# LSTM steps with the batch on partitions, a transpose on VectorE, and fillers in the gate bank

## The chip, the cores and the metric

One core of one Trainium2 chip runs the whole kernel. The metric is the device time of one launch in microseconds. The engines are called PE (TensorE; PEld is its weight load), DVE (VectorE), ACT (ScalarE), POOL (GpSimd) and SP (SyncE, which issues most transfers).

## The reference

A two-layer decoder on x of 16 sequences, 512 positions, 256 channels, in float32. Layer 0 is a gated linear scan, an attention over 64 context keys with 16 heads, and a dense map. Layer 1 has an LSTM of 20 units, whose states give a place and a width for each position; a weight that falls off with the distance from that place mixes the earlier positions. Then come a second attention and a mixture of 8 experts. The part that the change touches, cut:

```
xg = einsum('bsd,gd->bsg', x, W_ih) + b_ih + b_hh        # 16 x 512 x 80
def step(carry, xg_t):
    h, c = carry                                          # 16 x 20 each
    i, f, gg, o = split(xg_t + h @ W_hh.T, 4, axis=-1)
    c = sigmoid(f) * c + sigmoid(i) * tanh(gg)
    h = sigmoid(o) * tanh(c)
    return (h, c), h
```

The 512 steps depend on each other. Every sigmoid is taken as a tanh of half its argument, so one function serves all gates; the halves are folded into wcat.

## The kernel before

The positions are cut into four chunks of 128, the sequences into four groups of four. A unit is one group in one chunk. The program has seven stages. In stages 0 and 1 both lanes do layer-0 units of chunks 0 and 1. In stages 2, 3 and 4 lane 1 does layer-1 units of chunks 0, 1 and 2, while lane 0 does layer-0 units of chunks 2 and 3 in stages 2 and 3, and expert tiles take its place in stage 4. Stage 5 has the layer-1 units of the last chunk on both lanes beside experts, stage 6 the rest of the experts. The LSTM of chunk c runs in stage c+1: 128 steps a stage, in stages 1 to 4, 64 to a body in stage 1 (two bodies) and 32 to a body after that (four bodies a stage). The first body of stages 2 to 5 also holds the "rows" steps, which turn the LSTM states of a chunk into places and widths.

All engines run in an order fixed ahead. `planned_at` takes the steps of all streams with a cost for each (the numbers in `lstm_steps`, `attention_steps` and so on), places them one after another by a list rule (LSTM steps have the highest rank) and gives each engine its order; `planned` tries several paces for the LSTM gates and keeps the shortest plan. Gaps of PE in the plan are filled with matmuls of a constant ("warm", L950), which write to a spare bank, px, and which nobody reads. Engines wait for each other by semaphores only, and each engine takes its queue in order.

One LSTM step before: `slots[:, s]` holds, on partitions, the input part of the gates (0 to 79), ones, and the last h (96 to 115), with the batch along the free axis. PE loads wcat (128x128) as weights and streams 16 columns (L942), so that the four gates come out on partitions 0, 32, 64 and 96 of the bank pg. ACT takes the tanh of three gates to SBUF (L1109) and of the fourth to PSUM (L1110). DVE makes ukept (L1641), uin (L1643) and the cell (L1645), ACT its tanh (L1113), and DVE writes h straight to the next slot (L1649). Each eighth step also copies eight states to R (L1653), and POOL brings the inputs of eight steps (L1677).

In an attention, unit u has scores (L909), maxima, exponentials (L1161), in layer 1 a sum and a factor on POOL (L1719), transposes to `t_bank` (L923), an eviction (L1169), the product with the values (L933) and the normalisation (L1410). `one_bank` says that this product goes to `t_bank` as well; the transposes of unit u+1 then wait for the normalisation of unit u.

Of the kernel before, what the change touches and what calls it, by code (L numbers as in the profile page):

```python
# [318 lines left out]
def lstm_steps(count):  # L319

    steps = [("pool", "slots", k, 0.55, [("gates", 8 * k - 13)]) for k in range(count // 8)]
    for s in range(count):
        steps += [("pe", "gates", s, 0.34, [("state", s - 1), ("slots", s // 8)]), ("act", "tanh", s, 0.37, [("gates", s)]),
                  ("dve", "cell", s, 0.5, [("tanh", s)]), ("act", "tcell", s, 0.15, [("cell", s)]),
                  ("dve", "state", s, 0.17 if s % 8 < 7 else 0.6, [("tcell", s)])]
    return steps
# [22 lines left out]
def planned_at(stage, rows, spread, window):  # L349
# [3 lines left out]
    if stage < 2:  # L353
        streams[1] = layer0_steps()
    elif stage <= NC_:
        streams[1] = layer1_steps(stage - 2, rows, True)
    elif stage == NC_ + 1:
        streams[1] = layer1_steps(NC_ - 1, rows, True)
        streams[0] = layer1_steps(NC_ - 1, False, True, behind=1)
# [60 lines left out]
    for who, *key in order:  # L420
        key = tuple(key)
        if who == "pe":
            gap = start[key] - last
            if gap > IDLE and stage in WARM and (not rows or last > end[1, "wturn", 0]):
                kept += [("pe", 3, "warm", i) for i in range(int(gap * FILL / 0.22))]
            last = end[key]
        kept.append((who, *key))
# [68 lines left out]
def decoder_program(nc, a, out):  # L496
    ctx = ExitStack()
    with ctx:
# [6 lines left out]
        def sem(name):  # L505
            return ctx.enter_context(nc.semaphore(name))
# [34 lines left out]
        wih = sb("wih", [P, NH, 96])  # L541
        wcat = sb("wcat", [P, P])
        wms = sb("wms", [P, P])
# [14 lines left out]
        slots = sb("slots", [P, STEPS + 2, B])  # L558
        gates = sb("gates", [96, B])
        uin = sb("uin", [64, B])  # L560
        carry = sb("carry", [P, NH, B])
# [54 lines left out]
        pg = ps("pg", [P, NT])  # L616
        gate_in, cell = pg[0:PE_, 32:32 + B], pg[32:32 + PE_, 64:64 + B]
        ukept, tcell = pg[32:32 + PE_, 96:96 + B], pg[64:64 + PE_, 128:128 + B]
        pairs = [p0[:, 0:2 * NT], p1[:, 0:2 * NT]]
# [209 lines left out]
        def _(pe):  # L829
# [263 lines left out]
        def _(act):  # L1093
# [161 lines left out]
        def _(dve):  # L1255
# [570 lines left out]
```

## Time and profile before

| | us |
|---|---|
| median of 3 runs | 2635.24 (2631.95 to 2643.71) |
| profiled execution, whole | 2631.95 |
| its span | 2629.8 |
| PE busy in the span | 2302.6 (88%) |
| DVE busy | 1578.0 (60%) |
| ACT busy | 1425.8 (54%) |
| POOL busy | 1046.3 (40%) |
| stage 0 ends, stage 1 begins | 359 |
| stages 2, 3, 4, 5 begin | 695, 1275, 1823, 2244 |

PE's share includes the fillers. The mean granted clock of PE is 0.95 of 2.4 GHz; a stretch is at 1.2 or at 2.4 GHz, and a value between them is a mean. The chain that ended last is spread over all engines (PE 37%, no visible cause 24%, DVE 16%, POOL 12%, ACT 5%), and no line has more than 7% of it.

### The profile page before, as it was taken

The page shows a single profiled execution, that of the slowest core. Times are in us where ns is not written, and L with a number is a line of the kernel's source. Part 1 is how long each engine was busy: PE and PEld are TensorE (multiplying, and loading weights), DVE is VectorE, ACT ScalarE, POOL GpSimd, SP SyncE. Part 2 cuts the span into 40 slices and gives each one's busy share as a digit, 9 for nine tenths or more (in the row PEclk, how much of TensorE's full clock was granted, in tenths as well). Part 3 has the DMA queues.
Part 4 walks back from the last instruction along what each step waited for, and adds up shares of the span by engine and source line. Part 5 has one row for each costly group of instructions (what it writes and reads, how often), then busy time and mean ns, then how long its engine had stood idle before and what let it go on. Part 6 is the DMA issues. An engine that isn't in the chain of part 4 may idle for free.

```text
span 2629.8 us, 42733 instructions
## 1 busy us (share of the span) xinstructions
PE 2302.6 (88%) x11585; PEld 1499.8 (57%) x11585; DVE 1578.0 (60%) x5494; ACT 1425.8 (54%) x5145; POOL 1046.3 (40%) x1124
## 2 busy tenths in 40 slices
PE   5799999999899898989898989798888878697887
PEld 2365655656556564747465655556655546566664
DVE  4456477676665766666576767676645646364541
ACT  1263646658464554737474747464655646465632
POOL 0223241232233433333334343433555545487665
PEclk9899999999899999989899999998999999798989
DMA  4302020100302011111203030302353243353323
GB/s 161 99 11 64 14 62 1 51 9 1 94 9 70 17 53 35 46 49 30 48 17 94 1 95 0 86 16 81 103 126 97 78 121 90 112 163 98 92 62 105
DMA packets 203923, 168.32 MB, mean 64 GB/s; under 512 B 56847, under 2 KB 196717, under 8 KB 203452
## 3 DMA queue, kind: packets, MB, share of 16 engines
q1 hardware_dynamic: 189372, 140.73, 18.6%
q0 software_dynamic: 14336, 25.28, 3.3%
q8 instruction: 67, 1.10, 0.2%
q14 instruction: 148, 1.21, 0.2%
HBM read 125.11 MB, written 53.40 MB: 68 GB/s over the span
## 4 chain that ended last, share of the span: by engine, by line
PE 37%; issue 24%; DVE 16%; POOL 12%; ACT 5%; SPq 3%; DMA 2%; POOLq 0%; DVEq 0%; another core or an unknown queue 0%; ACTq 0%
PE p L970 7%; PE p L950 4%; PE p L873 4%; PE p L933 3%; PE p L909 3%; POOL l_scratch L1719 3%; PE p L867 3%; PE p L884 2%; PE pg L942 2%; PE p L923 2%; DVE l_xnat L1450 2%; POOL l_kbd L1712 2%; POOL l_xres L1665 2%; DVE ln_stats L1348 1%; PE p L1023 1%
## 5 line engine op out<-in xcount | busy, mean ns | idle before, releaser
L1161 ACT ACTIVATE l_scratch<-p,l_mx 128x64 f32<-128x64 f32 x2048 | 483.4, 323 | 30.8 <-DVE l_mx L1395 20.2
L950 PE MATMUL p<-warm 128*128 128x512 bf16 x1802 | 476.1, 394 | 1.2 <-DVE l_sums L1343 1.2
L1712 POOL TENSOR_TENSOR l_kbd<-l_kg,headmask 128x512 f32<-128x512 f32 x256 | 264.1, 1044 | 385.0 <-PE p L909 289.6
L942 PEld LDWEIGHTS pg<-slots,wcat 128*128 128x128 f32 x1024 | 174.7, 197 | 287.6 <-DVE slots L1649 218.6
L1697 POOL TENSOR_TENSOR ln_rstd<-ln_ve,neghalf 128x4 f32<-128x4 f32 x96 | 98.2, 1022 | 547.2 <-DVE ln_ve L1357 545.1
L942 PE MATMUL pg<-slots,wcat 128*128 128x16 f32 x1024 | 180.9, 252 | 125.7 <-DVE slots L1649 105.0
L933 PEld LDWEIGHTS p<-l_vg,l_scratch 128*128 128x128 f32 x2048 | 254.4, 193 | 62.3 <-ACT l_scratch L1169 37.7
L950 PEld LDWEIGHTS p<-warm 128*128 128x128 bf16 x1802 | 185.4, 107 | 173.5 <-issue 40.0
L933 PE MATMUL p<-l_vg,l_scratch 128*128 128x34 f32 x2048 | 264.0, 276 | 6.8 <-ACT l_scratch L1169 4.5
L909 PE MATMUL p<-l_kbd,l_qT 128*128 128x512 f32 x512 | 265.4, 600 | 0.6 <-POOL l_kbd L1712 0.5
L1719 POOL TENSOR_TENSOR l_scratch<-l_scratch,gp 128x512 f32<-128x512 f32 x128 | 162.5, 1270 | 221.3 <-DVE l_sums L1400 219.8
L1395 DVE TENSOR_REDUCE l_mx<-p 128x8 f32<-128x512 f32 x256 | 176.2, 690 | 93.9 <-PE p L909 86.8
L1641 DVE SCALAR_TENSOR_TENSOR pg<-gates,pg 20x16 f32<-20x16 f32 x512 | 89.8, 175 | 214.0 <-ACT gates L1109 194.1
L1109 ACT ACTIVATE gates<-pg 96x16 f32<-96x16 f32 x512 | 92.0, 180 | 219.9 <-PE pg L942 208.3
L867 PE MATMUL p<-ident,l_xnat 128*128 128x128 f32 x1024 | 158.4, 291 | 40.1 <-ACT l_xnat L1126 36.6
L1169 ACT ACTIVATE l_scratch<-p 128x512 f32<-128x512 f32 x256 | 153.6, 600 | 52.7 <-PE p L923 44.8
L1113 ACT ACTIVATE pg<-pg 20x16 f32<-20x16 f32 x512 | 77.3, 151 | 191.0 <-DVE pg L1645 179.5
L923 PE MATMUL p<-ident,l_scratch 128*128 128x128 f32 x1024 | 159.0, 282 | 22.7 <-DVE l_xnat L1410 16.8
L867 PEld LDWEIGHTS p<-ident,l_xnat 128*128 128x128 f32 x1024 | 124.6, 151 | 85.6 <-ACT l_xnat L1126 65.1
L1126 ACT ACTIVATE l_xnat<-l_xres,ln_shift,ln_rstd 128x256 f32<-128x256 f32 x160 | 87.1, 592 | 154.9 <-DVE ln_shift L1373 153.7
L923 PEld LDWEIGHTS p<-ident,l_scratch 128*128 128x128 f32 x1024 | 120.8, 148 | 81.2 <-issue 40.5
L1649 DVE SCALAR_TENSOR_TENSOR slots<-gates,pg 20x16 f32<-20x16 f32 x528 | 88.8, 171 | 104.8 <-ACT pg L1113 93.0
(281 smaller groups left out, 4381.7 us busy)
## 6 DMA issues: line engine op xcount, KB each, us to landing
xln<-xln_dram SPq DMA_DIRECT2D x40, 512.0 KB, 4.7
l_vg<-v_dram SPq DMA_DIRECT2D x32, 544.0 KB
x_dram<-l_xres SPq DMA_DIRECT2D x32, 512.0 KB, 4.2
l_kg<-k_dram SPq DMA_DIRECT2D x32, 256.0 KB
xln_dram<-l_xnat SPq DMA_DIRECT2D x16, 512.0 KB, 3.0
l_xres<-x_dram SPq DMA_DIRECT2D x16, 512.0 KB
x_dram<-l_xnat SPq DMA_DIRECT2D x16, 512.0 KB
xin<-in_x SPq DMA_DIRECT2D x12, 512.0 KB, 3.8
```

Of the source, the lines that this page charges most:

```text
L867: i = pe.transpose(banks[l][m][:, b * P:(b + 1) * P], src[:, b, m * P:(m + 1) * P], ident[:, :])
L909: pe.matmul(banks[l][j], w.qT[:, j, b * P:(b + 1) * P], w.kbd[b % 2][:, j, :, :].rearrange("p a k -> p (a k)"), start=False, stop=True).th ...
L923: i = pe.transpose(t_bank[l][:, p * P:(p + 1) * P], src, ident[:, :])
L933: i = pe.matmul(o_of(l, layer, c)[:, q * VW:(q + 1) * VW], w.exT[:, j, p, :], w.vg[:, b, q * VW:(q + 1) * VW], start=True, stop=True)
L942: pe.matmul(pg[:, 0:B], wcat[:, :], slots[:, s % STEPS, :], start=True, stop=True).then_inc(l_pe, 1)
L950: pe.matmul(banks[1][0] if layer > NC_ else px, warm[:, 0:P], warm[:, :], start=True, stop=True)
L970: i = pe.matmul(bank, w[:, k, half * P:(half + 1) * P], tiles[lane].xT[:, k, :], start=(k == 0), stop=(k == NH - 1))
L1161: i = act.activation(w.ex[b % 2][:, NE * j + h, :], banks[lane][j][:, h * SK:(h + 1) * SK], ACT.Exp, scale=-1.0, bias=w.mx[:, u % 4, h:h + 1])
L1169: act.activation(w.exT[:, i_ % 2, :, :], t_bank[lane].rearrange("p (a t) -> p a t", a=4), ACT.Identity).then_inc(t.exT, 1)
L1395: dve.tensor_reduce(w.mx[:, u % 4, :], banks[l][j].rearrange("p (a k) -> p a k", a=NE), AX_X, ALU.min).then_inc(t.top, 1)
L1712: pool.tensor_tensor(w.kbd[b % 2][:, j, :, :], w.kg[:, j, b:b + 1, :].broadcast_to([P, NE, SK]), headmask[:, :].rearrange("p (a o) -> p a ...
L1719: pool.tensor_tensor(ex, ex, gp[lane][:, b:b + 1, :].broadcast_to([P, NE, SK]), ALU.mult).then_inc(t.gated, 1)
```

## The change

The batch of a step now lies on partitions. PE loads the slot (128x16) as weights and streams wcat (80 columns), so all gates of a sequence stand side by side in one row. ACT takes one tanh of 16x80 to SBUF. Both inputs of uin now come from `gates` in SBUF. The new h goes to `hnew`, DVE waits for itself and transposes that 32x32 block into the slots. The cost that the plan takes for ACT's tanh and DVE's state are changed. In layer 1, except for the last chunk, the attention's product goes to px instead of `t_bank`. The fillers of stages 1 to 4 have 64 weight columns and write to partitions 64 to 127 of pg, and stages 2 to 4 may have them before the first `wturn` too.

```diff
-        steps += [("pe", "gates", s, 0.34, [("state", s - 1), ("slots", s // 8)]), ("act", "tanh", s, 0.37, [("gates", s)]),
+        steps += [("pe", "gates", s, 0.34, [("state", s - 1), ("slots", s // 8)]), ("act", "tanh", s, 0.23, [("gates", s)]),
                   ("dve", "cell", s, 0.5, [("tanh", s)]), ("act", "tcell", s, 0.15, [("cell", s)]),
-                  ("dve", "state", s, 0.17 if s % 8 < 7 else 0.6, [("tcell", s)])]
+                  ("dve", "state", s, 0.4 if s % 8 < 7 else 0.75, [("tcell", s)])]
...
-        streams[1] = layer1_steps(stage - 2, rows, True)
+        streams[1] = layer1_steps(stage - 2, rows, False)
...
-            if gap > IDLE and stage in WARM and (not rows or last > end[1, "wturn", 0]):
+            if gap > IDLE and stage in WARM and (stage <= NC_ or not rows or last > end[1, "wturn", 0]):
...
-        wcat = sb("wcat", [P, P])
+        wcat = sb("wcat", [P, 80])
...
-        gates = sb("gates", [96, B])
-        uin = sb("uin", [64, B])
+        gates = sb("gates", [B, 4 * PE_])
+        uin = sb("uin", [B, PE_])
+        hnew = sb("hnew", [32, 32])
...
-        gate_in, cell = pg[0:PE_, 32:32 + B], pg[32:32 + PE_, 64:64 + B]
-        ukept, tcell = pg[32:32 + PE_, 96:96 + B], pg[64:64 + PE_, 128:128 + B]
+        cell, ukept, tcell = (pg[0:B, j * P:j * P + PE_] for j in range(1, 4))
...
-        one_bank = lambda l, layer, c: True
+        one_bank = lambda l, layer, c: l == 0 or (layer == 1 and c == NC_ - 1)
...
-                pe.matmul(pg[:, 0:B], wcat[:, :], slots[:, s % STEPS, :], start=True, stop=True).then_inc(l_pe, 1)
+                pe.matmul(pg[0:B, 0:80], slots[:, s % STEPS, :], wcat[:, :], start=True, stop=True).then_inc(l_pe, 1)
...
-                    pe.matmul(banks[1][0] if layer > NC_ else px, warm[:, 0:P], warm[:, :], start=True, stop=True)
+                    if layer == NC_ + 1:
+                        pe.matmul(px, warm[:, 0:P], warm[:, :], start=True, stop=True)
+                    elif 1 <= layer <= NC_:
+                        pe.matmul(pg[64:128, :], warm[:, 0:64], warm[:, :], start=True, stop=True)
+                    else:
+                        pe.matmul(banks[1][0] if layer else pg[:, :], warm[:, 0:P], warm[:, :], start=True, stop=True)
...
-                    act.activation(gates[:, :], pg[0:96, 0:B], ACT.Tanh).then_inc(l_tanh, 1)
-                    act.activation(gate_in, pg[96:96 + PE_, 0:B], ACT.Tanh).then_inc(l_tanh, 1)
+                    act.activation(gates[:, 0:80], pg[0:B, 0:80], ACT.Tanh).then_inc(l_tanh, 1)
...
-            dve.memset(slots[96:128, 0:2, :], 0.0).then_inc(l_t, 1)
+            dve.transpose(slots[96:128, 0:2, :].rearrange("p s b -> p (s b)"), hnew[:, :]).then_inc(l_t, 1)
...
-                    dve.scalar_tensor_tensor(ukept, gates[32:32 + PE_, :], 1.0, cell, ALU.add, ALU.mult)
-                    dve.wait_ge(l_tanh, 2 * k + 2)
-                    dve.scalar_tensor_tensor(uin[32:32 + PE_, :], gates[0:PE_, :], 1.0, gate_in, ALU.add, ALU.mult).then_inc(l_u, 1)
+                    dve.scalar_tensor_tensor(uin[:, :], gates[:, 0:20], 1.0, gates[:, 60:80], ALU.add, ALU.mult)
+                    dve.scalar_tensor_tensor(ukept[:, :], gates[:, 20:40], 1.0, cell[:, :], ALU.add, ALU.mult).then_inc(l_u, 1)
                     dve.wait_ge(l_u, k + 2)
-                    dve.scalar_tensor_tensor(cell, ukept, 0.5, uin[32:32 + PE_, :], ALU.mult, ALU.add).then_inc(l_c, 1)
+                    dve.scalar_tensor_tensor(cell[:, :], ukept[:, :], 0.5, uin[:, :], ALU.mult, ALU.add).then_inc(l_c, 1)
                     return
                 dve.wait_ge(l_tc, k + 1)
-                for to in [0] * (s % STEPS == STEPS - 1) + [s % STEPS + 1]:
-                    i = dve.scalar_tensor_tensor(slots[96:96 + PE_, to, :], gates[64:64 + PE_, :], 1.0, tcell, ALU.add, ALU.mult)
-                i.then_inc(l_t, 1)
+                dve.scalar_tensor_tensor(hnew[0:B, 0:PE_], gates[:, 40:60], 1.0, tcell[:, :], ALU.add,
+                                         ALU.mult).then_inc(l_h, 1)
+                dve.wait_ge(l_h, k + 1)
+                if s % STEPS == STEPS - 1:
+
+                    dve.transpose(slots[96:128, 0:2, :].rearrange("p s b -> p (s b)"), hnew[:, :])
+                dve.transpose(slots[96:128, s % STEPS + 1:s % STEPS + 3, :].rearrange("p s b -> p (s b)"), hnew[:, :]).then_inc(l_t, 1)
```

The rest of the diff loads wcat without gaps between the gates, scales its columns 0 to 59 by 0.25 and 60 to 79 by 0.5, and clears hnew.

## Rows read from the trace of the kernel before

**Rows 1.** Windows, stages 1 to 4: length, busy us by engine, clock.

```profile
359.00:695.00 336.00, 319.27 (x1551) 196.30 (x1552) 238.67 (x953) 207.19 (x796) 87.05 (x79) 1.00 0.10 31
695.00:1275.00 580.00, 521.65 (x2574) 335.61 (x2574) 370.51 (x1276) 322.05 (x1207) 203.24 (x184) 0.94 0.15 40
1275.00:1823.00 548.00, 488.64 (x2457) 322.82 (x2456) 375.30 (x1270) 330.89 (x1211) 201.87 (x184) 0.95 0.17 48
1823.00:2244.00 421.00, 349.06 (x1903) 235.05 (x1902) 242.41 (x949) 230.29 (x922) 219.32 (x280) 0.94 0.35 98
```

**Rows 2.** The same windows for the filler matmuls (L950) alone, their sum.

```profile
sum 1885.00, PE 383.27 PEld 148.72; mean PE 95.82 PEld 37.18
```

**Rows 3.** Timeline of one LSTM step: start, us, engine, line.

```profile
2022.13 0.30 PEld L942 LDWEIGHTS pg<-slots,wcat 128*128 128x128 f32 x2 [0.22 <-issue]
...
2022.57 0.18 ACT L1109 ACTIVATE gates<-pg 96x16 f32<-96x16 f32 x1 [0.69 <-issue]
...
2022.78 0.15 ACT L1110 ACTIVATE pg<-pg 20x16 f32<-20x16 f32 x1
2022.79 0.17 DVE L1641 SCALAR_TENSOR_TENSOR pg<-gates,pg 20x16 f32<-20x16 f32 x1 [0.70 <-issue]
2022.97 0.16 DVE L1643 SCALAR_TENSOR_TENSOR uin<-gates,pg 20x16 f32<-20x16 f32 x1
2023.17 0.18 DVE L1645 SCALAR_TENSOR_TENSOR pg<-pg,uin 20x16 f32<-20x16 f32 x1
2023.38 0.15 ACT L1113 ACTIVATE pg<-pg 20x16 f32<-20x16 f32 x1 [0.45 <-DVE pg L1645]
2023.56 0.17 DVE L1649 SCALAR_TENSOR_TENSOR slots<-gates,pg 20x16 f32<-20x16 f32 x1 [0.22 <-ACT pg L1113]
2023.79 0.30 PEld L942 LDWEIGHTS pg<-slots,wcat 128*128 128x128 f32 x2 [0.44 <-issue]
```

**Rows 4.** L942 in stage 1, 2 with 3, 4: idle, times.

```profile
L942 PE MATMUL pg<-slots,wcat x256: 179/263/283, 359.0 to 690.3; 128*128 128x16 f32 x128
...
  DVE slots L1649: 63.5, 106
...
  DVE slots L1649: 206.5, 183
...
  DVE slots L1649: 53.6, 65
```

**Rows 5.** Lines near the new operations: least, median, most ns; a mean.

```profile
L1342 DVE MEMSET slots<- x1: 85/85/85, 82.8 to 82.8; 32x32 f32 x1
...
L1653 DVE TENSOR_SCALAR R<-slots x64: 271/275/2001, 383.3 to 2240.7; 32x128 f32 x36, 32x128 f32<-32x128 f32 x28
...
L1000 PEld LDWEIGHTS p<-ident,decay x4: 89/114/137, 712.5 to 2255.7; 128*16 128x16 f32 x4
...
L1244 ACT ACTIVATE xh<-p 128x128 f32<-128x128 f32 x56 | 15.6, 278 | 31.0 <-PE p L1080 21.8 <-remote 5.0 <-issue 3.4
```

**Rows 6.** Small DVE operations (least, median, most), then one of POOL.

```profile
L1643 DVE SCALAR_TENSOR_TENSOR uin<-gates,pg x512: 159/160/162, 360.0 to 2238.9; 20x16 f32<-20x16 f32 x171
...
L1362 DVE TENSOR_TENSOR ln_tmp<-ln_rstd x16: 147/1002/1636, 98.7 to 1694.4; 128x4 f32<-128x4 f32 x16
...
L1373 DVE SCALAR_TENSOR_TENSOR ln_shift<-ln_mv,ln_rstd x80: 129/164/3232, 144.6 to 2536.0; 128x4 f32<-128x4 f32 x80
...
L1712 POOL TENSOR_TENSOR l_kbd<-l_kg,headmask 128x512 f32<-128x512 f32 x256 | 264.1, 1044 | 385.0 <-PE p L909 289.6 <-DMA mask<-in_mask 95.2
```

**Rows 7.** A window of a stage 3 body with both attentions.

```profile
1480.00:1522.00 42.00, 40.56 (x269) 30.95 (x268) 30.30 (x110) 38.42 (x164) 16.30 (x12) 1.00 0.05 15
```

**Rows 8.** L923 in stages 2 and 3, idle ahead of it.

```profile
  DVE l_xnat L1410: 6.7, 17
```

**Rows 9.** First 40 us of stage 2; then L858 (64 columns).

```profile
695.00:735.00 40.00, 29.69 (x108) 18.25 (x107) 25.41 (x75) 18.18 (x67) 16.13 (x17) 0.74 0.08 25
...
55.00:70.00 15.00, 13.09 (x117) 7.54 (x116) 1.00 0.49 174
```

More of the change, by code:

```diff
@@ L641, in decoder_program @@
         po = [Position(lane, sb, sem) for lane in range(2)]
-        l_in, l_pe, l_tanh, l_u, l_c, l_tc, l_t, l_out = (
-            sem(n) for n in ("l_in", "l_pe", "l_tanh", "l_u", "l_c", "l_tc", "l_t", "l_out"))
+        l_in, l_pe, l_tanh, l_u, l_c, l_tc, l_h, l_t, l_out = (
+            sem(n) for n in ("l_in", "l_pe", "l_tanh", "l_u", "l_c", "l_tc", "l_h", "l_t", "l_out"))
         z_pe, z_exp, z_land, z_small = (sem(n) for n in ("z_pe", "z_exp", "z_land", "z_small"))
@@ L683, in decoder_program @@
         ]
-        by_gate = lambda w: w.rearrange("p (q w) -> p q w", w=32)[:, :, 0:PE_]
         late_loads = [
-            (by_gate(wcat[0:80, :]), a["c_gatesel"].rearrange("p (q w) -> p q w", w=PE_)),
-            (by_gate(wcat[96:116, :]), a["W_hh"].rearrange("p (q w) -> p q w", w=PE_)),
+            (wcat[0:80, :], a["c_gatesel"]), (wcat[96:116, :], a["W_hh"]),
             (wms[80:81, :], a["b_mu_sig"]), (wms[96:116, :], a["W_mu_sig"]),
@@ L1108, in act_lstm @@
                     act.wait_ge(l_pe, k + s + 1)
-                    act.activation(gates[:, :], pg[0:96, 0:B], ACT.Tanh).then_inc(l_tanh, 1)
-                    act.activation(gate_in, pg[96:96 + PE_, 0:B], ACT.Tanh).then_inc(l_tanh, 1)
+                    act.activation(gates[:, 0:80], pg[0:B, 0:80], ACT.Tanh).then_inc(l_tanh, 1)
                 else:
                     act.wait_ge(l_c, k + s + 1)
-                    act.activation(tcell, cell, ACT.Tanh, scale=0.5).then_inc(l_tc, 1)
+                    act.activation(tcell[:, :], cell[:, :], ACT.Tanh, scale=0.5).then_inc(l_tc, 1)
             def act_step(lane, layer, family, i_, c, g, n, m):
@@ L1268, in _ @@
                 dve.memset(t, 0.0)
+            dve.memset(hnew[:, :], 0.0)
             dve.memset(slots[:, :, :], 0.0)
@@ L1291, in _ @@
             dve.tensor_scalar(biasQ[1][:, :], biasQ[1][:, :], -0.25, None, ALU.mult)
-            dve.tensor_scalar(wcat[96:128, 0:96], wcat[96:128, 0:96], 0.25, None, ALU.mult)
-            dve.tensor_scalar(wcat[96:128, 96:128], wcat[96:128, 96:128], 0.5, None, ALU.mult)
+            dve.tensor_scalar(wcat[96:128, 0:60], wcat[96:128, 0:60], 0.25, None, ALU.mult)
+            dve.tensor_scalar(wcat[96:128, 60:80], wcat[96:128, 60:80], 0.5, None, ALU.mult)
             dve.tensor_scalar(wms[96:128, :], wms[96:128, :], 0.5, None, ALU.mult)
@@ L1635, in dve_lstm @@
                 if family == "cell":
-                    dve.wait_ge(l_tanh, 2 * k + 1)
+                    dve.wait_ge(l_tanh, k + 1)
                     if isinstance(k, int) and k == 0:
-                        dve.memset(cell, 0.0).then_inc(l_u, 1)
+                        dve.memset(cell[:, :], 0.0).then_inc(l_u, 1)
                         dve.wait_ge(l_u, 1)
-                    dve.scalar_tensor_tensor(ukept, gates[32:32 + PE_, :], 1.0, cell, ALU.add, ALU.mult)
-                    dve.wait_ge(l_tanh, 2 * k + 2)
-                    dve.scalar_tensor_tensor(uin[32:32 + PE_, :], gates[0:PE_, :], 1.0, gate_in, ALU.add, ALU.mult).then_inc(l_u, 1)
+                    dve.scalar_tensor_tensor(uin[:, :], gates[:, 0:20], 1.0, gates[:, 60:80], ALU.add, ALU.mult)
+                    dve.scalar_tensor_tensor(ukept[:, :], gates[:, 20:40], 1.0, cell[:, :], ALU.add, ALU.mult).then_inc(l_u, 1)
                     dve.wait_ge(l_u, k + 2)
-                    dve.scalar_tensor_tensor(cell, ukept, 0.5, uin[32:32 + PE_, :], ALU.mult, ALU.add).then_inc(l_c, 1)
+                    dve.scalar_tensor_tensor(cell[:, :], ukept[:, :], 0.5, uin[:, :], ALU.mult, ALU.add).then_inc(l_c, 1)
                     return
                 dve.wait_ge(l_tc, k + 1)
-                for to in [0] * (s % STEPS == STEPS - 1) + [s % STEPS + 1]:
-                    i = dve.scalar_tensor_tensor(slots[96:96 + PE_, to, :], gates[64:64 + PE_, :], 1.0, tcell, ALU.add, ALU.mult)
-                i.then_inc(l_t, 1)
+                dve.scalar_tensor_tensor(hnew[0:B, 0:PE_], gates[:, 40:60], 1.0, tcell[:, :], ALU.add,
[4 more added lines that the diff above has]
+                dve.transpose(slots[96:128, s % STEPS + 1:s % STEPS + 3, :].rearrange("p s b -> p (s b)"), hnew[:, :]).then_inc(l_t, 1)
                 if s % 8 == 7:
```

## The prediction

> **What bounds the kernel now.** I read the windows by stage first. LSTM steps (L942, then the tanh, cell and state operations) run only in stages 1 to 4, from 359 to 2244 us [rows 1]; stage 0 ahead and stages 5 and 6 behind hold none, and their plans don't change, so 745 of the 2630 us stay as they are. In none of the four is an engine full: TensorE (PE) shows 83 to 95%, but 383 us of its time in stages 1 to 4 are planned filler matmuls [rows 2]; without them it is at 69% of the 1885 us. VectorE (DVE) is at 65%, ScalarE (ACT) at 58%. What sets the time is waiting in orders fixed ahead: four queues, two lanes and a recurrence whose steps are threaded one by one through all of it.
>
> Then one undisturbed step in order of time [rows 3]: weights 0.30 and the matmul's tail to 0.44 with its hop, tanh of three gates 0.18, tanh of the fourth 0.15, three DVE operations of 0.17, 0.16 and 0.18, tanh 0.15, the state 0.17, each with a hop of 0.03 to 0.06. From one weight load to the next it takes 1.66 us. Stage 1 is 336 us for 128 steps, 2.63 a step: the mean is above the bare chain because the operations stand behind other lanes' work in the queues.
>
> Last the waits: the reader is to see that PE stood idle ahead of its gate matmul until the state of the last step was there in 106 of 128 steps of stage 1, in 183 of 256 in stages 2 and 3, in 65 of 128 in stage 4 [rows 4], 354 of 512, for 324 us in sum, 0.9 a time. Each wait also holds the other lanes' matmuls queued behind L942. So the length of a step is paid in many places.
>
> **The change, part by part, on the chain of a step.**
> - *Matmul.* Now 16 weight columns and 80 moving ones instead of 128 and 16. A weight load of 16 columns took 0.09 to 0.14 at stage starts, where the clock is low [rows 5], against 0.15 here at the full one. Over two passes that saves 0.15 at most; five times the moving columns may cost 0.04. I take -0.05.
> - *Tanh.* One instruction of 16x80 instead of two. 16 elements from PSUM took 0.18 [rows 3], 128 took 0.28 [rows 5]; 80 lie at 0.24. The chain was 0.18+0.03+0.15=0.36, so -0.12, on ACT's queue too.
> - *Cell.* The product with the kept cell (0.17) ran beside the second tanh; now both products stand behind the one tanh: +0.18 with its gap.
> - *State.* The product (0.17) stays, then a wait of DVE on itself and a 32x32 transpose. The trace has no transpose. From below, a 32x32 memset, 0.085; from above, a 32x128 copy, 0.275 [rows 5]. Two 32-wide passes, in and out, bring it near the copy, so 0.20; with the gap +0.24. Behind it on DVE stand the other lanes' reductions and norms, later by as much.
> - Sum +0.25 a step (ends +0.03 and +0.41). The transpose into slot 0 every 32nd step replaces the second product there: nothing.
>
> The Trainium skill, "VectorE: DVE Perf Modes" (The three transpose paths), gives 311 ns for a 128x128 bf16 transpose on VectorE; no run here shows it. With it the step would be 0.11 longer.
>
> *A lock with GpSimd.* The three LSTM products of before read one operand from PSUM each, and in 512 steps the one that makes uin never left 159 to 162 ns [rows 6]. Small DVE operations with two SBUF inputs are not so steady: L1362 has 147 ns at least, 1002 in the median and 1636 at most, L1373 129, 164 and 3232; the long ones are about one GpSimd instruction longer, such as L1712's 1044 ns. After the change uin reads both inputs from gates, in SBUF. GpSimd is busy 26% of stage 1 and 36% of stages 2 and 3 [rows 1]; an instruction that is met has on average half its 1.04 us left, so 0.14 to 0.19 a step if every meeting blocks. The transpose has one SBUF input as L1653 has, which was once at 2001 ns; that goes into the upper end. Nothing is the lower end, as L1373's median is near its minimum. I take 0.10. So a step grows by 0.35.
>
> The Trainium skill, "SBUF — State Buffer" (Who interferes with whom), says that a DVE instruction with two SBUF inputs contends with a GpSimd one that reads SBUF, and one with at most one such input doesn't. The rows agree. Without the rule and its lock the sum below would be 23 us lower.
>
> *What of it is on the path.* In stage 1 the steps run from its first microsecond to five before its last (359.0 to 690.3, [rows 4]); there I count each of the 106 waiting steps whole: 37 us. In stages 2 to 4 there are 32 steps to a body of some 140 us instead of 64 to 168, and a late step can push a filler or work with slack, so I count half: 183x0.35/2=32 and 65x0.35/2=11. Together +80.
>
> *What it gives back.* ACT: where both lanes take exponentials ACT is busy 38.4 of 42 us [rows 7]. I count such a stretch in each of the 8 bodies of stages 2 and 3, with some 10 steps in it (42 us at 1128/256=4.4 a step), times 0.12: 10, and with stage 4 12 us (ends 0, and 61 if ACT decided in all 512). Bank: with the output of the layer-1 attention in px, a transpose of the next unit no longer waits for the normalisation. PE waited 6.7 us for it in stages 2 and 3, 17 times [rows 8], both lanes together: 4 (ends 0 and 7). Clock: the first 40 us of stage 2 have PE at 0.74, which is 21 us at 1.2 GHz and the rest at 2.4, and 29.7 us busy [rows 9]. Fillers are now planned there too. If 10 of the busy microseconds lie in the slow half, 5 are stretch, and as PE is idle a quarter of the time there, half of that is felt: 2.5 a stage, 7 for three (ends 0 and 15). Fillers have 64 columns now; the 64-column matmuls of the start ran at clock 1.00 [rows 9]. They go to partitions 64 to 127 of the gates' bank and wait for nothing: no cost taken. The loads of wcat and the memsets are ahead of all this, some hundred ns.
>
> *The order.* Every order of stages 1 to 4 is computed anew from the costs 0.23, 0.40 and 0.75. What that alone is worth can be seen: stage 3 has more work than stage 2 (a second history chunk in lane 1), yet takes 548 us against 580 [rows 1]. So plus or minus 30 us, centred on nothing, until a mechanism says which.
>
> Sum: +80-12-4-7=+57. The profiled execution took 2631.95 us for a span of 2629.8; with it 2689. It lies 3.3 below the median of the three runs shown, 2635.24, which with the sum gives 2692. Measurement can tell about 0.5%, 13 us.
>
> **Rivals.**
> 1. *Forecast*: about 230 of the 354 steps count. 2692, own range 2660 to 2725. Chance 0.45.
> 2. *Every waiting step counts*: DVE takes its queue in order and is busy 239 of stage 1's 336 us already, to which 128x0.34=43 come, so nothing is absorbed: 354x0.35=124, less 23: 2736. For it: PE waits of 0.9 us a time. Against it: 383 us of fillers. 0.15.
> 3. *The narrow fillers don't keep the clock up*: with all of stages 1 to 4 as at the stage starts (0.74 instead of 0.95), 1295 us of real PE work would stretch by 28%, 363 us, a quarter of it felt: +90 on top, 2780. Against it the 64-column matmuls at 1.00. 0.05.
> 4. *Stages 2 to 4 absorb it*: only stage 1 pays, with a lock of 0.05: 106x0.30=32, less 23: 2644, no difference. For it: the fillers that a late step can replace, and only half as many steps to a body. Against it: 183 waits in stages 2 and 3. 0.18.
> 5. *Faster, by the new order*: knowing the true state time, the plan puts filler or other work where PE now waits in stages 2 and 3, and stage 2 comes down to stage 3's time: -32, and stages 2 to 4 pay nothing: +37-23-32=-18, 2617. It decides once order and gifts, 55 us, outweigh the steps, which is under 157 counting steps. 0.17.
>
> So slower 0.65, same 0.18, faster 0.17. The range goes from 2625 (most of rival 4, part of 5) to 2750 (rival 2 and the transpose at its upper end).
>
> **What would show each step.** Gate tanh at 0.24, 512 instead of 1024; a transpose at 0.20, 528 of them; uin's maximum far above its median if the lock is real; shortest step 1.9 instead of 1.66; stage 1 near 373 us, stages 2 and 3 together near 1128+20, stage 4 near 430, the rest unchanged; PE's granted clock in the first 40 us of stages 2 to 4 above 0.9. The prediction is wrong if stages 2 to 4 together don't grow, or if the fill leaves the clock low.

## The result, and the profile after

The kernel after takes 2718.16 us in the median of four runs (2716.49 to 2726.72), the one before, run beside it, 2633.59. The ratio is 1.0324, with a 95% interval of 1.0284 to 1.0364: slower by 85 us (forecast +57, to 2692, with a range of 2625 to 2750). All ratios below are to the kernel before on the same chip; one per cent is 26 us. Those of the experiments have intervals of plus or minus 0.2 to 0.6 points, 5 to 15 us, so a difference between two of them is known to some 15 us. In us they are turned by 2635.

The same windows as in [rows 1], with the bounds of the kernel after (length, busy us of PE, PEld, DVE, ACT, POOL, granted clock, DMA share, GB/s), and stages 5 and 6 in a last one:

```profile
359.00:733.00 374.00, 346.57 (x1567) 186.94 (x1567) 261.78 (x1083) 176.40 (x668) 89.91 (x84) 0.97 0.10 29
733.00:1315.00 582.00, 539.69 (x2580) 317.01 (x2579) 382.42 (x1409) 287.06 (x1077) 201.97 (x180) 0.95 0.14 39
1315.00:1878.00 563.00, 519.67 (x2492) 310.50 (x2492) 396.38 (x1396) 295.76 (x1083) 202.86 (x185) 0.95 0.16 47
1878.00:2333.00 455.00, 400.90 (x1930) 235.12 (x1930) 274.34 (x1071) 201.94 (x792) 216.91 (x276) 0.89 0.32 90
2333.00:2718.00 385.00, 313.23 (x1621) 219.27 (x1620) 166.57 (x477) 187.77 (x592) 254.31 (x332) 0.90 0.38 108
```

Stage 1 grew by 37 us (forecast 373 us, measured 372 to 374 by where one cuts), stages 2 and 3 by 3 and 15, stage 4 by 37; stages 5 and 6 kept their length within 4. DVE is busy 88 us longer in the four windows. ACT is busy 129 us shorter; the LSTM's own tanh instructions, 1024 now and 1536 before, make up 60 of that by their durations (186.9 us against 246.6). So the time rose although ACT had less to do: its busy sum doesn't set it. The clock in stages 1 to 3 is 0.97, 0.95 and 0.95, against 1.00, 0.94 and 0.95 of [rows 1]. In stage 4 it fell from 0.94 to 0.89.

One undisturbed step, as in [rows 3] (start, us, engine, line):

```profile
686.35 0.11 PEld L940 LDWEIGHTS pg<-wcat,slots 128*16 128x16 f32 x2 [0.43 <-DVE slots L1656]
686.35 0.31 PE L940 MATMUL pg<-wcat,slots 128*16 128x80 f32 x2
...
686.70 0.23 ACT L1112 ACTIVATE gates<-pg 16x80 f32<-16x80 f32 x1 [0.56 <-PE pg L940]
...
686.96 0.17 DVE L1644 SCALAR_TENSOR_TENSOR uin<-gates 16x20 f32<-16x20 f32 x1 [0.66 <-ACT gates L1112]
687.06 0.16 DVE L1645 SCALAR_TENSOR_TENSOR pg<-gates,pg 16x20 f32<-16x20 f32 x1
687.25 0.17 DVE L1647 SCALAR_TENSOR_TENSOR pg<-pg,uin 16x20 f32<-16x20 f32 x1
...
687.46 0.14 ACT L1115 ACTIVATE pg<-pg 16x20 f32<-16x20 f32 x1
...
687.63 0.16 DVE L1650 SCALAR_TENSOR_TENSOR hnew<-gates,pg 16x20 f32<-16x20 f32 x1 [0.20 <-ACT pg L1115]
687.83 0.20 DVE L1656 STREAM_TRANSPOSE slots<-hnew 32x32 f32<-32x32 f32 x1
688.09 0.11 PEld L940 LDWEIGHTS pg<-wcat,slots 128*16 128x16 f32 x2 [0.17 <-DVE slots L1656]
```

From load to load it takes 1.74 us against 1.66. The bare chain has grown by 0.08, not by 0.25. But most steps aren't bare. The lines of the step over the whole trace (least, median, most ns):

```profile
L940 PE MATMUL pg<-wcat,slots x1024: 229/242/341, 359.4 to 2326.9; 128*16 128x80 f32 x171
...
L1112 ACT ACTIVATE gates<-pg x512: 209/226/227, 359.7 to 2327.2; 16x80 f32<-16x80 f32 x171
...
L1644 DVE SCALAR_TENSOR_TENSOR uin<-gates x512: 115/167/4564, 360.1 to 2327.4; 16x20 f32<-16x20 f32 x171
...
L1656 DVE STREAM_TRANSPOSE slots<-hnew x512: 160/204/207, 363.2 to 2328.4; 32x32 f32<-32x32 f32 x171
```

The third row is the one to see. In [rows 6] uin never left 159 to 162 ns; now it has 167 in the median and up to 4564. The page's group of that line (busy us, mean ns, idle before) gives the size:

```profile
L1644 DVE SCALAR_TENSOR_TENSOR uin<-gates 16x20 f32<-16x20 f32 x512 | 202.5, 395 | 206.9 <-ACT gates L1112 192.0
```

That is 202.5 less 512x0.167, 117 us above the median, in 118 of 512 instructions of over 0.3 us. What it stands in can be read from the timeline around one of the longest (start, us):

```profile
2154.71 0.23 ACT L1112 ACTIVATE gates<-pg 16x80 f32<-16x80 f32 x1 [0.38 <-PE pg L940]
...
2154.93 1.04 POOL L1718 TENSOR_TENSOR l_kbd<-l_kg,headmask 128x512 f32<-128x512 f32 x1
2154.97 4.56 DVE L1644 SCALAR_TENSOR_TENSOR uin<-gates 16x20 f32<-16x20 f32 x1
...
2155.93 1.26 POOL L1725 TENSOR_TENSOR l_scratch<-l_scratch,gp 128x512 f32<-128x512 f32 x1
...
2157.16 2.33 POOL L1671 TENSOR_TENSOR l_xres<-l_xres,rowO 128x1024 f32<-128x1024 f32 x1
2159.46 0.16 DVE L1645 SCALAR_TENSOR_TENSOR pg<-gates,pg 16x20 f32<-16x20 f32 x1
...
2159.75 0.69 DVE L1398 TENSOR_REDUCE l_mx<-p 128x8 f32<-128x512 f32 x1
2159.86 0.14 ACT L1115 ACTIVATE pg<-pg 16x20 f32<-16x20 f32 x1 [4.14 <-DVE pg L1647]
...
2160.48 0.39 PE L905 MATMUL p<-l_neg,same 128*128 128x512 bf16 x1 [3.75 <-ACT l_scratch L1163]
```

uin starts 0.04 us behind L1718 on GpSimd and ends at 2159.53, as the third of three wide GpSimd instructions, which follow each other without a gap, ends at 2159.49. All of DVE's queue is held, ACT behind it for 4.14 us and PE for 3.75. Such a hold of a DVE instruction by GpSimd's work is what is called the lock below. It shows in the ends too: each of the 118 long uin ends 27 to 40 ns behind the end of a GpSimd instruction (L1725, L1718 or L1671 in 114 of them), whether it took 0.3 us or 4.56. Of the 512 uin, 63 start while L1725 is under way (58 of them take over 0.2 us), 46 during L1718 (43) and 17 during L1671 (17); eleven start during L1703, a power on 128x4 elements that takes 1.02 us, and none of those is over 0.19. One of the eleven:

```profile
1505.53 1.01 POOL L1703 TENSOR_TENSOR ln_rstd<-ln_ve,neghalf 128x4 f32<-128x4 f32 x1 [0.19 <-DVE ln_ve L1360]
...
1505.99 0.16 DVE L1644 SCALAR_TENSOR_TENSOR uin<-gates 16x20 f32<-16x20 f32 x1
```

The waits on the other hand became fewer. PE's idle time ahead of the gate matmul, for stages 1, 2, 3 and 4 as in [rows 4] (us, times):

```profile
  DVE slots L1656: 76.0, 80
...
  DVE slots L1656: 56.9, 43
...
  DVE slots L1656: 97.2, 99
...
  DVE slots L1656: 51.7, 55
```

277 times and 282 us, where [rows 4] have 354 and 324. And the first 40 us of stages 2 and 3 and the first 37 of stage 4, where fillers are now planned:

```profile
733.00:773.00 40.00, 38.59 (x141) 19.68 (x140) 28.13 (x111) 16.10 (x57) 16.28 (x14) 0.85 0.10 27
1315.00:1355.00 40.00, 36.49 (x146) 18.87 (x147) 24.94 (x89) 18.73 (x58) 16.25 (x17) 0.91 0.14 37
1878.00:1915.00 37.00, 28.50 (x138) 16.50 (x138) 20.87 (x79) 12.32 (x43) 11.09 (x15) 0.82 0.29 85
```

In stage 2 that is clock 0.85 for the 0.74 of [rows 9].

### The profile page after: what moved, and what is told of

Read it like the earlier page. It is cut to its first block and busy times, and to the rows that moved or that the text cites. A ratio compares the mean times of both kernels' runs of the same rounds, so it can differ in the third digit from the quotient of the medians.

```text
span 2717.9 us, 42457 instructions
## 1 busy us (share of the span) xinstructions
PE 2429.8 (89%) x11677; PEld 1457.4 (54%) x11677; DVE 1666.4 (61%) x6007; ACT 1296.7 (48%) x4633; POOL 1047.2 (39%) x1124
## 5 line engine op out<-in xcount | busy, mean ns | idle before, releaser
L1163 ACT ACTIVATE l_scratch<-p,l_mx 128x64 f32<-128x64 f32 x2048 | 465.1, 306 | 29.6 <-DVE l_mx L1398 27.5
L951 PE MATMUL pg<-warm 128*64 128x512 bf16 x1528 | 424.7, 411 | 0.0
L1718 POOL TENSOR_TENSOR l_kbd<-l_kg,headmask 128x512 f32<-128x512 f32 x256 | 265.1, 1046 | 384.8 <-PE p L907 289.0
L1703 POOL TENSOR_TENSOR ln_rstd<-ln_ve,neghalf 128x4 f32<-128x4 f32 x96 | 98.2, 1023 | 628.7 <-DVE ln_ve L1360 627.2
L1644 DVE SCALAR_TENSOR_TENSOR uin<-gates 16x20 f32<-16x20 f32 x512 | 202.5, 395 | 206.9 <-ACT gates L1112 192.0
L931 PEld LDWEIGHTS p<-l_vg,l_scratch 128*128 128x128 f32 x2048 | 265.5, 200 | 60.5 <-issue 28.8
L1112 ACT ACTIVATE gates<-pg 16x80 f32<-16x80 f32 x512 | 113.2, 221 | 355.1 <-PE pg L940 343.4
L951 PEld LDWEIGHTS pg<-warm 128*64 128x64 bf16 x1528 | 154.5, 115 | 186.5 <-issue 82.2
L940 PE MATMUL pg<-wcat,slots 128*16 128x80 f32 x1024 | 165.1, 244 | 96.7 <-DVE slots L1656 85.0
L1725 POOL TENSOR_TENSOR l_scratch<-l_scratch,gp 128x512 f32<-128x512 f32 x128 | 162.1, 1267 | 229.8 <-DVE l_sums L1403 228.9
L940 PEld LDWEIGHTS pg<-wcat,slots 128*16 128x16 f32 x1024 | 57.4, 95 | 332.4 <-DVE slots L1656 196.8
L1115 ACT ACTIVATE pg<-pg 16x20 f32<-16x20 f32 x512 | 73.7, 144 | 273.2 <-DVE pg L1647 265.4
L1146 ACT ACTIVATE l_xT<-p 128x512 f32<-128x512 f32 x192 | 106.6, 590 | 58.4 <-PE p L865 57.8
```

The source lines that it names most:

```text
L931: i = pe.matmul(o_of(l, layer, c)[:, q * VW:(q + 1) * VW], w.exT[:, j, p, :], w.vg[:, b, q * VW:(q + 1) * VW], start=True, stop=True)
L940: pe.matmul(pg[0:B, 0:80], slots[:, s % STEPS, :], wcat[:, :], start=True, stop=True).then_inc(l_pe, 1)
L951: pe.matmul(pg[64:128, :], warm[:, 0:64], warm[:, :], start=True, stop=True)
L1163: i = act.activation(w.ex[b % 2][:, NE * j + h, :], banks[lane][j][:, h * SK:(h + 1) * SK], ACT.Exp, scale=-1.0, bias=w.mx[:, u % 4, h:h + 1])
L1644: dve.scalar_tensor_tensor(uin[:, :], gates[:, 0:20], 1.0, gates[:, 60:80], ALU.add, ALU.mult)
L1718: pool.tensor_tensor(w.kbd[b % 2][:, j, :, :], w.kg[:, j, b:b + 1, :].broadcast_to([P, NE, SK]), headmask[:, :].rearrange("p (a o) -> p a ...
```

## The experiments

The theory after the result: what costs is uin, whose two inputs now both lie in SBUF, while GpSimd works there too. The rivals: the longer chain by itself (transpose and second product); the new order; the bank and the fillers. First one kernel without uin's second SBUF input, and one that gives the kernel before such an input.

**e1_no_lock** is after with one operand changed:

```
-  dve.scalar_tensor_tensor(uin[:, :], gates[:, 0:20], 1.0, gates[:, 60:80], ALU.add, ALU.mult)
+  dve.scalar_tensor_tensor(uin[:, :], gates[:, 0:20], 1.0, cell[:, :], ALU.add, ALU.mult)
```

It leaves the fourth gate out of the cell; the instructions, orders and sizes are the same.

> The changed kernel, but uin multiplies the gate with the cell (in PSUM) instead of the fourth gate (in SBUF): the same number and order of instructions, one SBUF input less; it leaves the fourth gate out of the recurrence. In the changed kernel uin took 395 ns in the mean against 167 in the median, 117 us above 512 medians. Theory A, the lock with GpSimd is most of the loss: uin stays under 200 ns at most and the time falls by 50 to 80 us, to 2640 to 2670. Theory B, the longer chain and what it does to the fixed order are most of it: the time falls by under 25 us, to 2695 or more. My prediction's split (lock 0.10 of 0.35 a step) would give back 23.

2619.59 us, 0.9917 (0.9883 to 0.9951). uin is steady again:

```profile
L1644 DVE SCALAR_TENSOR_TENSOR uin<-gates,pg x512: 110/161/165, 361.5 to 2222.8; 16x20 f32<-16x20 f32 x171
```

So the lock costs 1.0324 less 0.9917, 107 us, which is more than the 50 to 80 expected, and all the rest of the change, the transpose included, makes the kernel faster by 22. With the same fillers the clock of stages 1 to 4 is 0.99, 0.97, 0.98 and 0.93 here.

**e2_before_lock** is before with the fourth tanh written to SBUF; nothing else:

```
+  gate_in = sb("gate_in", [PE_, B])[:, :]
-  gate_in, cell = pg[0:PE_, 32:32 + B], pg[32:32 + PE_, 64:64 + B]
+  cell = pg[32:32 + PE_, 64:64 + B]
```

> The kernel before, but the fourth tanh goes to SBUF instead of PSUM, so that uin has two SBUF inputs; nothing else changed, the order the same. Theory A: uin's mean goes from 160 to about 390 ns with a maximum over 3000, and the time rises by 40 to 80 us, to 2675 to 2715. Theory B: it rises by under 20 us, since the waits fall beside other work.

2718.68 us, 1.0276 (1.0224 to 1.0328), +73 us.

```profile
L1644 DVE SCALAR_TENSOR_TENSOR uin<-gates,gate_in x512: 164/165/3190, 361.4 to 2326.2; 20x16 f32<-20x16 f32 x171
```

The mean is 345 ns, 92 us above the median in sum. One operand in SBUF is enough to make the kernel before almost as slow as the kernel after.

**e3_before_longer_state** lengthens the chain alone: before with the state product made twice, the first time to a tile that nobody reads, and DVE's wait for it.

```
+  dve.scalar_tensor_tensor(hkept, gates[64:64 + PE_, :], 1.0, tcell, ALU.add, ALU.mult).then_inc(l_h, 1)
+  dve.wait_ge(l_h, k + 1)
```

> The kernel before with a second, dependent product of 0.17 us and a wait of DVE on itself ahead of the state: each step 0.205 us longer, no lock, same order. It prices a longer chain. Counting as in the prediction (230 steps) +47 us, 2681; every waiting step (354) +73, 2707; if other work covers it, under +15.

2690.46 us, 1.019 (1.0132 to 1.0247), +50 us. The step grew by 0.205 (0.17 and its gap), so 50/0.205=244 steps paid it (170 to 317 over the interval). The forecast had 230.

**e4_layout_only** is after with the bank and the fillers as before; the gate's new layout and the new costs stay.

```
-  streams[1] = layer1_steps(stage - 2, rows, False)
+  streams[1] = layer1_steps(stage - 2, rows, True)
-  if gap > IDLE and stage in WARM and (stage <= NC_ or not rows or last > end[1, "wturn", 0]):
+  if gap > IDLE and stage in WARM and (not rows or last > end[1, "wturn", 0]):
-  one_bank = lambda l, layer, c: l == 0 or (layer == 1 and c == NC_ - 1)
+  one_bank = lambda l, layer, c: True
-  pe.matmul(pg[64:128, :], warm[:, 0:64], warm[:, :], start=True, stop=True)
+  pe.matmul(px, warm[:, 0:P], warm[:, :], start=True, stop=True)
...
```

The cut line puts the fillers of stage 0 back to px as well.

> The changed kernel with the attention's product back in t_bank, the fillers 128 columns wide in px and none of them at the stage starts: only the LSTM's layout and its costs in the plan are left of the change. The prediction has bank and fillers as a gain of 11 us, so 2729. Rival: the wider use of fillers costs time (they are waited for), and this is 10 to 30 us faster than the changed kernel, 2690 to 2708.

2677.44 us, 1.0134 (1.0092 to 1.0177), +35: the bank and the fillers, forecast at -11, cost 50 us (interval 35 to 65), more than either expectation had.

```profile
L1644 DVE SCALAR_TENSOR_TENSOR uin<-gates x512: 115/168/4565, 361.0 to 2277.0; 16x20 f32<-16x20 f32 x171
```

Here the mean is 370 ns, 103 us above the median in sum, against 117 in after.

**e7_layout_no_lock** is e4 with e1's operand (the fourth gate left out), to see whether they do so by themselves.

> The layout alone (attention's product in t_bank, wide fillers in px, none at the stage starts), and uin with the cell as its second input as in e1, which leaves the fourth gate out. It completes a square: lock or none, bank and fillers changed or not. If the lock costs the same in both, 98 us, this is at 2677-98=2580; if bank and fillers only hurt because of where they put uin against GpSimd's work, it is no faster than e1, about 2620, and the lock costs some 57 us here.

2612.37 us, 0.9905 (0.987 to 0.994). The lock is worth 60 us in this layout, and without the lock the bank and the fillers cost nothing that can be told (0.9917 against 0.9905). Their 50 us exist only beside the lock.

**e8_fillers_only** is after with the bank alone put back (`one_bank` true, `layer1_steps(stage - 2, rows, True)`); the new fillers stay.

> The changed kernel with the attention's product back in t_bank; the fillers stay narrow, in pg, and at the stage starts too. Theory C, the bank change is what cost 41 us between e4 and the changed kernel: 2677 to 2685. Theory D, the fillers cost it: 2710 or more.

2695.8 us, 1.0211 (1.0168 to 1.0253). It falls between: beside the lock, the bank costs 30 us (1.0324 less 1.0211) and the fillers 20, each known to some 15.

**e9_no_start_fill** is after without the fillers at the stage starts:

```
-  if gap > IDLE and stage in WARM and (stage <= NC_ or not rows or last > end[1, "wturn", 0]):
+  if gap > IDLE and stage in WARM and (not rows or last > end[1, "wturn", 0]):
```

> The changed kernel without fillers ahead of the first wturn in stages 2 to 4. The prediction has them as a gain of 7 us: 2725. Theory D, they are in the way of work there: 2700 or less.

2743.9 us, 1.0407 (1.0374 to 1.044): without them 22 us more, where both expectations had a smaller effect or a gain. The first 40 us of stages 2, 3 and 4 fall back to the clock of before:

```profile
733.00:773.00 40.00, 31.18 (x104) 17.75 (x105) 25.08 (x104) 14.63 (x53) 13.50 (x13) 0.70 0.10 27
1320.00:1360.00 40.00, 29.76 (x110) 15.77 (x109) 21.79 (x77) 16.83 (x53) 16.17 (x17) 0.74 0.20 40
1886.00:1926.00 40.00, 24.87 (x116) 16.25 (x115) 22.07 (x86) 13.39 (x45) 12.15 (x16) 0.70 0.33 97
```

But in the profiled executions stages 1 to 4 grew by 12 us only, and stages 5 and 6, in whose order nothing was changed, by 20 (402.7 against 382.2). The one of e9 took 2754 us, 10 more than its median, so a part of the 20 may be this execution's alone.

**e5_before_new_costs** is before with the new costs, thus the order alone:

```
-  ("act", "tanh", s, 0.37, [("gates", s)])
+  ("act", "tanh", s, 0.23, [("gates", s)])
-  ("dve", "state", s, 0.17 if s % 8 < 7 else 0.6, [("tcell", s)])
+  ("dve", "state", s, 0.4 if s % 8 < 7 else 0.75, [("tcell", s)])
```

> The kernel before with the changed kernel's costs in the plan (0.23, 0.40, 0.75) and nothing else: only the order and the fillers of stages 1 to 4 move. The prediction has the order alone as plus or minus 30 us; if the costs that fit the operations matter, 10 to 40 us slower, 2645 to 2675; within 13 us if the order hardly matters.

2633.23 us, 0.9974 (0.9951 to 0.9998), -7 us (-13 to -1). Stage 1 grew by 15, stages 2 and 3 lost 6 and 20, stage 4 grew by 9: an order moves one stage by as much as 20 us, and the four cancel.

**v1_fourth_gate_psum** was meant as the version that beats both. The fourth gate keeps its own tanh into PSUM, so uin has one input there; everything else is the change's.

```
-  act.activation(gates[:, 0:80], pg[0:B, 0:80], ACT.Tanh).then_inc(l_tanh, 1)
+  act.activation(gates[:, 0:60], pg[0:B, 0:60], ACT.Tanh).then_inc(l_tanh, 1)
+  act.activation(gate_in, pg[0:B, 60:80], ACT.Tanh).then_inc(l_tanh, 1)
```

The cell, its kept part and its tanh move to partitions 32 to 47 of the bank, the product with the kept cell (ukept) goes ahead of uin again, and the plan has 0.37 for the tanh.

> The changed kernel with the fourth gate's tanh in an instruction of its own to PSUM (partitions 0 to 15), cell, ukept and their tanh on partitions 32 to 47, and ukept ahead of uin, so that no product has two SBUF inputs; the plan has 0.37 for the two tanh. All work is done. The step's chain is as in the changed kernel, ACT has 0.16 more a step. If the lock is the loss: e1's 2620 and up to 20 us for ACT, 2620 to 2645. If not: 2700 or more.

2677.42 us, 1.0153 (1.0118 to 1.0188). uin stays at 161 ns, yet the kernel is 62 us behind e1. Either the second tanh costs that, or the order that follows from 0.37.

**e10_fourth_gate_new_costs** is v1 with the plan's 0.23, so with e1's order.

> The run with the fourth gate in PSUM again, with 0.23 for the tanh as in the changed kernel and in e1, so the order is theirs and only ACT's second instruction (0.16 a step) is more than in e1. If ACT's load and the chain are what made that run 57 us slower than e1: again 2670 to 2680. If it was the order that 0.37 gave: 2630 to 2645.

2669.09 us, 1.012 (1.0092 to 1.0149). The order accounts for 9 of the 62 us, which the two intervals don't tell from nothing; 53 come with the second tanh, 138 ns on ACT in each step. The shortest step, from weight load to weight load, is 1.83 us here and 1.73 in e1 (the two loads of each, e10 first):

```profile
2171.91 0.11 PEld L941 LDWEIGHTS pg<-wcat,slots 128*16 128x16 f32 x2 [0.63 <-issue]
...
2173.74 0.11 PEld L941 LDWEIGHTS pg<-wcat,slots 128*16 128x16 f32 x2 [0.87 <-DVE slots L1659]
```

```profile
1923.39 0.11 PEld L940 LDWEIGHTS pg<-wcat,slots 128*16 128x16 f32 x2 [0.41 <-DVE slots L1656]
...
1925.12 0.11 PEld L940 LDWEIGHTS pg<-wcat,slots 128*16 128x16 f32 x2 [0.76 <-DVE slots L1656]
```

So 0.10 lie on the chain. About 10 of the 53 lie in stages 5 and 6, which hold no LSTM step (399.6 against 389.4, see the table).

**v4_copy_to_psum** keeps one tanh and breaks the lock on DVE. It is e4 with a copy of the fourth gate to PSUM, all of the reference computed:

```
+  gate_in = pg[0:B, P + 64:P + 64 + PE_]
...
-  dve.scalar_tensor_tensor(uin[:, :], gates[:, 0:20], 1.0, gates[:, 60:80], ALU.add, ALU.mult)
-  dve.scalar_tensor_tensor(ukept[:, :], gates[:, 20:40], 1.0, cell[:, :], ALU.add, ALU.mult).then_inc(l_u, 1)
+  dve.tensor_copy(gate_in, gates[:, 60:80]).then_inc(l_g, 1)
+  dve.scalar_tensor_tensor(ukept[:, :], gates[:, 20:40], 1.0, cell[:, :], ALU.add, ALU.mult)
+  dve.wait_ge(l_g, k + 1)
+  dve.scalar_tensor_tensor(uin[:, :], gates[:, 0:20], 1.0, gate_in, ALU.add, ALU.mult).then_inc(l_u, 1)
```

> The layout-only kernel (e4) with a copy by DVE of the fourth gate to PSUM, so that uin has one SBUF input; all work is done, nothing is added on ACT. Against the same kernel without lock (2612) one DVE operation of 0.13 us on 0.1 us of chain: at 240 steps +24 to +40, so 2636 to 2652; under 2626 it would beat both. The copy itself may meet the lock; then nearer 2677.

2615.65 us (2610.87 to 2622.01), 0.9917 (0.9887 to 0.9946): faster than both kernels, by 22 us than before, and below the 2636 to 2652 expected. The copy and uin (ns), and one step of it beside a wide GpSimd instruction:

```profile
L1645 DVE COPY pg<-gates x512: 152/169/172, 359.7 to 2218.6; 16x20 f32<-16x20 f32 x171
...
L1648 DVE SCALAR_TENSOR_TENSOR uin<-gates,pg x512: 161/162/165, 359.9 to 2218.8; 16x20 f32<-16x20 f32 x171
```

```profile
667.77 2.35 POOL L1674 TENSOR_TENSOR l_xres<-l_xres,rowF 128x1024 f32<-128x1024 f32 x1 [3.49 <-ACT l_xnat L1129]
...
668.32 0.17 DVE L1645 COPY pg<-gates 16x20 f32<-16x20 f32 x1
668.41 0.16 DVE L1646 SCALAR_TENSOR_TENSOR pg<-gates,pg 16x20 f32<-16x20 f32 x1
668.53 0.16 DVE L1648 SCALAR_TENSOR_TENSOR uin<-gates,pg 16x20 f32<-16x20 f32 x1
```

116 of the 512 copies start under one of GpSimd's products of 128x512 or 128x1024, and not one of them is over 172 ns. The copy makes the shortest step longer, 1.88 us against 1.73 in e7, the same kernel without copy and fourth gate. The loads of v4:

```profile
667.71 0.11 PEld L941 LDWEIGHTS pg<-wcat,slots 128*16 128x16 f32 x2 [0.42 <-issue]
...
669.59 0.11 PEld L941 LDWEIGHTS pg<-wcat,slots 128*16 128x16 f32 x2 [0.17 <-DVE slots L1659]
```

At 230 steps these 0.14 us would be 33; the two ratios differ by 3 (give or take 12). One more DVE instruction in each step is far cheaper than the lock, and here cheaper than e3's price of a longer chain. Why is open.

**v6_copy_and_start_fill** is e8 with the same copy, that is v4 with the fillers of the change, in the hope of their stage starts.

> The copy of the fourth gate to PSUM on the kernel of e8: attention's product in t_bank, narrow fillers in pg, also at the stage starts. All work is done. If start fillers give back the 10 us that stages 1 to 4 lost without them: 2606. If they are even without the lock: 2616, the time of the copy on e4. If narrow fillers cost: 2630 or more.

2637.79 us, 1.001 (0.9993 to 1.0026), 24 us slower than v4. Of that 11 lie in stages 5 and 6 (396.7 against 385.9). v4 stays the best.

Lengths by stage from single profiled executions, each beside its ratio (us; stages 5 and 6 together):

| kernel | 1 | 2 | 3 | 4 | 5+6 | ratio |
|---|---|---|---|---|---|---|
| before | 335.6 | 580.1 | 547.9 | 421.3 | 386.0 | 1 |
| after | 372.2 | 583.1 | 563.0 | 458.0 | 382.2 | 1.0324 |
| e1_no_lock | 355.4 | 562.8 | 528.2 | 423.2 | 389.4 | 0.9917 |
| e5_before_new_costs | 350.4 | 574.1 | 528.1 | 430.7 | 390.6 | 0.9974 |
| e10_fourth_gate_new_costs | 364.0 | 569.8 | 543.6 | 432.1 | 399.6 | 1.012 |
| v4_copy_to_psum | 356.2 | 565.9 | 526.0 | 420.5 | 385.9 | 0.9917 |

## Why the prediction was right or wrong, by its steps

The direction and the range held. The mechanism held in part: the waiting on a longer step was to cost 80 us, 57 of them for the longer chain and 23 for the lock. The runs show the reverse: the lock makes the loss, and the change without it is faster (e1). The terms were off by more than the error of the whole, in opposite directions, so the nearness of 2692 to 2718 is largely luck.

- *The bare chain*: forecast +0.25 a step, measured +0.08 (1.74 for 1.66). By its pieces, from the two timelines: load to tanh 0.35 for 0.44 (-0.09, forecast -0.05); tanh to uin 0.26 for 0.40 (-0.14, forecast -0.12); uin to the cell 0.29 for 0.20 (+0.09, forecast +0.18); state to the next load 0.46 for 0.23 (+0.23, forecast +0.24). Tanh and transpose were sized well, 226 ns for 240 and 204 for 200. The step that failed is "both products stand behind the one tanh: +0.18": L1645 starts 0.07 before uin ends, so the second product adds half of what I gave it; the matmul saved more than I took. By 230 steps this is 18 us instead of 57.
- *The lock*: forecast 0.10 a step and 23 us, from GpSimd's busy share with half an instruction left at a meeting. Measured 0.23 a step (117/512), and 107 us in time. Even my upper bound, 0.19 if every meeting blocks, was too low, because uin can stay held over several GpSimd instructions in a row (4.56 us over three of them), and because the time follows another rule than 230 steps of 512: 107 us for 117 us of holding, 73 for 92 in e2, 60 for 103 in e4, so 0.6 to 0.9 us for each. A held DVE queue delays the other lanes' work too, as PE's 3.75 us in the timeline above. The upper end for the transpose was not needed, as it never took over 207 ns.
- *Both together*: 0.31 a step for 0.35, which is an agreement of two errors. Stage 1 came out at 373 us as forecast by yet another chance: uin was held only 0.14 a step there. Of its 37 us the lock is 17 (after against e1), and the new order by itself gave 15 in the kernel before (e5); 5 are left for the longer chain, where 37 were forecast for chain and lock.
- *Which steps count*: 230 forecast, 244 (170 to 317) by e3, but v4's copy, 0.14 on the chain, cost 3 us where this count has 33. So the count is borne out for one lengthening and not for the other; one price for every tenth of a microsecond is not shown. The spread over the stages failed: stage 4 was to come near 430 us and took 458, while stages 2 and 3 were to grow by 20 together and grew by 18. In stage 4 uin was held 0.28 a step on average (0.18 and 0.32 in stages 2 and 3), and the clock was lower.
- *ACT's relief*: forecast 12 us, from some 80 steps between exponentials in stages 2 and 3. e10, which keeps the second tanh and has no lock, is 53 us behind e1. If 0.10x230=23 of it are chain and 10 lie in stages 5 and 6, an estimate of 20 is left for ACT's queue; without these two it is 53. So the relief was probably counted too low, by how much stays open, since v4 puts the price of 230 steps in doubt.
- *The bank*: forecast -4. Beside the lock it costs 30, give or take 15 (after against e8). Without the lock, bank and fillers together change nothing that can be told (e1 against e7).
- *The start fill*: the clock there rose, to 0.85, 0.91 and 0.82 (0.70, 0.74 and 0.70 without the fill, e9), but only in stage 3 above the 0.9 that was forecast. Stages 1 to 4 gain 12 us by it (e9), forecast 7.
- *The order*: plus or minus 30, centred on nothing; e5 measured -7, with -20 to +15 in single stages.
- *Rivals*: 2 (every waiting step counts, 2736) lies nearer to the measured 2718 than the forecast's 2692. Its mechanism isn't borne out by that: e3's interval, 170 to 317 steps, doesn't reach its 354, and v4's copy, which cost 3 us, speaks against it more strongly. 3 (the clock falls everywhere) is out, by 0.97, 0.95 and 0.95 in stages 1 to 3. 4 and 5 are out, as the stages 2 to 4 grew by 55 us. Without the lock stages 2 and 3 do come down, to 563 and 528 us (e1), and the kernel is 22 us faster, which is near rival 5's time. Of its cause, the new order, a part is there: e5 has the same 528 us in stage 3. But the order gives stage 1 15 us more and is worth only -7 in all.

With the measured sizes the sum without the lock is: chain +18, order -7, ACT's queue -20 by the estimate above, so about -9, where e1 has -22. The two are within the error of such differences, 15 us, and no closer check. The lock's 107 are the difference of the result and e1, so that adding them gives the result is no check at all.

The Trainium skill, "SBUF — State Buffer" (Who interferes with whom), has a VectorE instruction with two SBUF inputs contend with a GpSimd instruction that reads SBUF, and one with at most one such input, outside the modes that use two ports, not. The runs agree with both halves: 118 long uin of 512 with two inputs, 0 with one (e1, e7, e10, v1, v4). L1703 reads SBUF too, so by the rule it should have contended with uin; its eleven meetings show no hold, nor do 31 with the same kind of instruction in e2 (no uin over 166 ns), and here the measurement decides.

Two more things stay open. Why bank and fillers cost 50 us beside the lock and nothing without it: a guess is that they move uin to other places against GpSimd's products, but the holding in after and e4 differs by 14 us only (117 and 103). And why stages 5 and 6, in whose order nothing was changed, take 382 to 393 us in some kernels and 397 to 403 in others (v1, e9, e10, v6), with the clock at 0.87 in e9 and 0.90 in after. The sums for the fillers (after against e9, v4 against v6) contain this. They have opposite signs, and what the fillers are worth is not settled.

## What to carry to other kernels

When operands are moved between memories, count for each DVE instruction how many inputs it reads from SBUF before counting its nanoseconds: here one operand of 16x20 elements was worth 107 us, more than any other part of the change. A lock is to be priced by the runs of back-to-back work on the engine that holds it, not by that engine's mean busy share, and by all that queues behind the held instruction. Where such an operand can't be avoided, a short copy of it to the other memory may be cheaper: v4's cost 3 us. If a forecast's total comes out near the measured one, check each term by an experiment of its own; this total was within 28 us with two terms wrong by 40 and 84.

## What the runs showed that was not expected

- A held DVE instruction isn't always released between two GpSimd instructions that follow each other closely: 4.56 us over three of 1.04, 1.26 and 2.33 us.
- What holds is not a matter of duration: GpSimd's power on 128x4 takes 1.02 us and held none of the eleven uin that met it; its product on 128x512 takes 1.04 us and held 43 of 46.
- A DVE copy of 16x20 elements from SBUF to PSUM took 152 to 172 ns in 512 cases under the same load.
- Two DVE products that don't depend on each other start 0.10 us apart while each lasts 0.17.
- A weight load of 16 columns took 95 ns a pass (the 128-column pair took 0.30 in [rows 3]), a 32x32 transpose of 4-byte elements on DVE 204 ns.
